# All loops straight, masked cross-attention and state space layer rewritten, last key's terms taken out of the products per batch

### Which function is being tuned?

```python
# layer 1: cross-attention with a mask (x0 in the kernel)
q, k, v = split(x @ Wq + bq), split(ctx @ Wk + bk), split(ctx @ Wv + bv)
scores = where(mask > 0, -1e9, q @ k.T / 4)        # 128 x 16 heads x 32 x 257
x = x + merge(softmax(scores) @ v) @ Wo + bo
# layer 2: state space layer (m0)
xc, z = split(x @ W_in.T);  xs = silu(conv3(xc));  dt = softplus(...) + 1e-5
s[t] = exp(-exp(A_log) * dt[t]) * s[t-1] + Bp[t] * dt[t] * xs[t]   # 256 channels x 16 states, 32 steps
x = x + ((C * s.sum(states) + D_param * xs) @ W_out.T) * silu(z)
# layer 4: cross-attention with sigmoid (x1)
x = x + (sigmoid(q @ k.T / 4) @ v) @ Wo.T
```

### What does the change do?

x0 is `masked_attention` now, m0 uses `begin_state_space` and a new `state_space`, x1 loses its products with the 257th key's values per batch, and all loops of all layers are unrolled. In x0 the scores contract over 64 rows in two row groups, probabilities are not divided before the weighted sum but its result is, and values and turned probabilities stay float32 in one part. In m0 the three taps of the convolution are folded into weights, TensorE forms B times dt*xs in PSUM by products over 32 rows with a matrix that holds B on a diagonal, the scan is cut into pieces of 128x1024 and reads them there, and GpSimd adds the upper 8 states to the lower 8 before TensorE sums. The core of the diff, removed lines of the rewritten functions left out:

```diff
--- before.py
+++ after.py
@@ -178,803 +176,568 @@
...
+def masked_attention(nc, d, xres, con, norm):
...
+            def split(b):
+                g, j = b // GB, b % GB
+                hi, lo = ctxp[g % 2]
+                pool.wait_ge(ctx_in[g % 2], 16 * (g // 2 + 1))
+                wait(pool, v_mm, b - 7)
+                src = ctx32[g % 2][:, j]
                 pool.tensor_scalar(hi[:, j], src, 1.0, 1.0, ALU.mult, ALU.mult).then_inc(ctx_hi, 1)
+                pool.wait_ge(ctx_hi, b + 1)
                 pool.tensor_tensor(lo[:, j], src, hi[:, j], ALU.subtract).then_inc(ctx_split, 1)
...
+            def spread(g):
                 pool.wait_ge(q_lo, g + 1)
                 wait(pool, s_mm, (g - 1) * GB)
+                wait(pool, sx_mm, g - 1)
+                for k in range(2):
+                    src = qp[k][:].rearrange("p c (j q) -> p (c j) q", q=T)
+                    pool.tensor_tensor(
+                        qbd[g % 2][k][:].rearrange("p c j h q -> p (c j) h q"),
+                        src.unsqueeze(2).to_broadcast([P, C * GB, 4, T]),
+                        con["mask4h"][:].unsqueeze(1).unsqueeze(3).to_broadcast([P, C * GB, 4, T]), ALU.mult)\
+                        .then_inc(qbd_ready, 1)
...
+            def spread_sums(g):
+                pool.wait_ge(share_done, g + 1)
+                wait(pool, sum_mm, g)
+                pool.tensor_tensor(sums[:], eye_q[:].unsqueeze(1).unsqueeze(1).to_broadcast([P, 4, GB, T]),
+                                   sm[g % 2][:].rearrange("p j s -> p s j").unsqueeze(3).to_broadcast([P, 4, GB, T]),
+                                   ALU.mult).then_inc(sums_done, 1)
+                pool.wait_ge(taken, (g + 1) * GB)
+                pool.tensor_tensor(lasts[:], eye_q[:].unsqueeze(1).unsqueeze(1).to_broadcast([P, 4, GB, T]),
+                                   plast[g % 2][:].rearrange("p j s -> p s j").unsqueeze(3).to_broadcast([P, 4, GB, T]),
+                                   ALU.mult).then_inc(lasts_done, 1)
...
+            def last_keys():
+                pe.wait_ge(last_lo, 1)
+                for h in range(C):
+                    last = products(psK[:, h * NB:(h + 1) * NB],
+                                    [part(W["k"], lambda w: w[:, cc, h * P:(h + 1) * P]) for cc in range(C)],
+                                    [part(lastp, lambda x: x[:, cc, :]) for cc in range(C)])
+                last.then_inc(kx_mm, 1)
+                for h in range(C):
+                    last = products(psV[:, h * NB:(h + 1) * NB],
+                                    [part(W["v"], lambda w: w[:, cc, h * P:(h + 1) * P]) for cc in range(C)],
+                                    [part(lastp, lambda x: x[:, cc, :]) for cc in range(C)])
+                last.then_inc(vx_mm, 1)
...
+            def last_scores(g):
+                pe.wait_ge(qbd_ready, 2 * (g + 1))
+                wait(pe, o_norm, g - 1)
+                if g == 0:
+                    pe.wait_ge(kx_lo, 1)
+                for j in range(GB):
+                    for c in range(C):
+                        last = products(psX[:, j * 4:j * 4 + 4].rearrange("p (r c) -> p c r", r=RG)[:, c, :],
+                                        [part(qbd[g % 2], lambda x: x[:, c, j].rearrange("p h q -> p (h q)"))],
+                                        [part(kxp, lambda x: x[:, c, :, g * GB + j])])
+                last.then_inc(sx_mm, 1)
...
+            def keys(b):
                 pe.wait_ge(ctx_split, b + 1)
+                if b == 0:
+                    pe.wait_ge(kx_lo, 1)
                 wait(pe, k_lo, b)
                 for h in range(C):
+                    last = products(psK[:, h * LAST:(h + 1) * LAST],
+                                    [part(W["k"], lambda w: w[:, cc, h * P:(h + 1) * P]) for cc in range(C)],
+                                    [part(ctxp[b // GB % 2], lambda x: x[:, b % GB, cc, :]) for cc in range(C)])
                 last.then_inc(k_mm, 1)
...
+            def scores(b):
+                g, j = b // GB, b % GB
+                if j == 0:
+                    pe.wait_ge(qbd_ready, 2 * (g + 1))
+                pe.wait_ge(k_lo, b + 1)
+                wait(pe, s_min, 4 * b)
+                for c in range(C):
+                    for q, k in ((0, 0), (0, 1), (1, 0)):
+                        for r in range(RG):
+                            rows = slice(64 * r, 64 * r + 64)
+                            to = r * 512 + c * LAST
+                            last = pe.matmul(psS[:, to:to + LAST],
+                                             qbd[g % 2][q][rows, c, j].rearrange("p h q -> p (h q)"),
+                                             K[b % NK][k][rows, c, :], start=(q, k) == (0, 0), stop=(q, k) == (1, 0))
+                last.then_inc(s_mm, 1)
+            def turn(b):
+                pe.wait_ge(exp_done, b + 1)
+                wait(pe, pt_first, b)
+                wait(pe, pt_second, b)
                 for kt in range(2):
+                    for s in range(4):
+                        last = pe.transpose(psT[:, kt * 512 + s * P:kt * 512 + (s + 1) * P],
+                                            prob[b % NP][:, s, kt * P:(kt + 1) * P], con["ident"][:])
+                last.then_inc(t_mm, 1)
+            def attend(b):
+                pe.wait_ge(v_out, b + 1)
+                pe.wait_ge(pt_first, b + 1)
+                pe.wait_ge(pt_second, b + 1)
+                if b % 2 == 0:
+                    wait(pe, o_ext, b // 2)
+                for kt in range(2):
+                    for c in range(C):
+                        to = (c * 2 + b % 2) * P
+                        for r in range(RG):
+                            s = r * C + c
+                            last = pe.matmul(psO[64 * r:64 * r + 64, to:to + P],
+                                             V[b % NV][:, kt, c * P + 64 * r:c * P + 64 * r + 64],
+                                             pT[b % NW][:, kt, s * P:(s + 1) * P],
+                                             start=b % 2 == 0 and kt == 0 and c == 0, stop=kt == 1, skip_group_check=True)
                 last.then_inc(pv_mm, 1)
+            last_keys()
+            xnT(0)
+            keys(0)
+            queries(0)
+            keys(1)
+            last_scores(0)
+            for b in SLOTS:
+                g, j = b // GB, b % GB
+                batch(scores, b)
                 if j == 0:
+                    group(output, g - 2)
+                batch(keys, b + 2)
+                if j == 1:
+                    group(queries, g + 1)
+                if j == 2:
+                    group(denominators, g - 1)
+                if j == 3:
+                    group(last_scores, g + 1)
+                batch(turn, b - 1)
+                batch(values, b)
                 if j == 0:
+                    group(xnT, g + 1)
+                batch(attend, b - 2)
...
+            def take_pT(b):
+                act.wait_ge(t_mm, b + 1)
+                wait(act, pv_mm, b - NW + 1)
+                act.activation(pT[b % NW][:, 0, :], psT[:, 0:512], ACT.Copy).then_inc(pt_first, 1)
...
+            def minima(b):
+                g, j = b // GB, b % GB
+                dve.wait_ge(placed, b + 1)
+                dve.wait_ge(s_mm, b + 1)
+                for s in range(4):
+                    dve.tensor_tensor_reduce(prob[b % NP][:, s, 0:LAST], psS[:, s * LAST:(s + 1) * LAST],
+                                             masked[g % 2][:, j, :], -SC, lastv[g % 2][:, j, s:s + 1], ALU.add, ALU.min,
+                                             nm[b % NP][:, s:s + 1]).then_inc(s_min, 1)
+            def take_pT(b):
+                dve.wait_ge(t_mm, b + 1)
+                wait(dve, pv_mm, b - NW + 1)
+                dve.tensor_copy(pT[b % NW][:, 1, :], psT[:, 512:1024]).then_inc(pt_second, 1)
...
+            def normalise(g):
+                dve.wait_ge(sum_mm, g + 1)
+                dve.wait_ge(o_ext, 2 * g + 2)
+                dve.wait_ge(vx_done, 1)
+                dve.tensor_tensor(term[:].rearrange("p c j t -> p (c j) t"), psM[:, 256:512].rearrange("p (n t) -> p n t", t=T),
+                                  vx[:, g].rearrange("p c j -> p (c j)").unsqueeze(2).to_broadcast([P, C * GB, T]), ALU.mult)\
+                    .then_inc(term_done, 1)
+                dve.wait_ge(term_done, g + 1)
+                row = oT[g % 2][:].rearrange("p c j t -> p (c j t)")
+                dve.tensor_tensor(row, row, term[:].rearrange("p c j t -> p (c j t)"), ALU.add).then_inc(term_added, 1)
+                dve.wait_ge(term_added, g + 1)
+                dve.tensor_tensor(row, row, psA, ALU.mult).then_inc(o_norm, 1)
...
         def run(eng, body):
-            body(0)
-            with eng.Fori(1, LASTI) as i:
+            for i in range(LASTI + 1):
                 body(i)
-            body(LASTI)
...
+            def last_term(i, gp):
                 g = i * 2 + gp
-                wait_apart(pool, vxr_in[gp], (i + 1) * 64, pool_passed)
```

(194 more changed lines are left out.)

1492 lines of the change are left out of this document (510 added, 982 removed).

### Where does the old version spend its time?

The page is one execution under the profiler, slowest core; times in us unless marked ns, Lnnn a source line. Parts: engine busy times, 40 slices in busy tenths (PEclk is TensorE's granted clock), DMA queues, the critical chain, the costliest instruction groups (busy, mean ns, idle before and its releaser), DMA issues. The chain is left out here.

```text
span 3518.9 us, 90993 instructions
## 1 busy us (share of the span) xinstructions
PE 2720.3 (77%) x31804; PEld 2189.2 (62%) x31805; DVE 2655.9 (75%) x5369; ACT 1910.5 (54%) x4496; POOL 1954.8 (56%) x1937
## 2 busy tenths in 40 slices
PE   3988898888885566665555969999998588545888
PEld 2776777777774344444443558888886466544666
DVE  4998899999996799999995367767776688663333
ACT  2666666666664544444432457777776466343333
POOL 4876777877782445555560056656663577424222
PEclk9999999999997677778777989999999799757999
DMA  4111111111100111111100021211210000252110
GB/s 131 56 48 43 46 46 54 54 53 37 54 25 12 73 49 49 49 48 48 49 24 26 1 85 55 67 54 54 67 54 26 3 2 2 69 191 83 34 35 27
DMA packets 89732, 174.17 MB, mean 49 GB/s; under 512 B 11264, under 2 KB 74784, under 8 KB 81216
## 3 DMA queue, kind: packets, MB, share of 16 engines
q1 hardware_dynamic: 84864, 156.85, 13.8%
q0 software_dynamic: 4672, 14.57, 1.2%
HBM read 156.42 MB, written 14.96 MB: 49 GB/s over the span
## 5 line engine op out<-in xcount | busy, mean ns | idle before, releaser
L1785 POOL TENSOR_TENSOR m_s<-m_bbc,m_u 128x2048 f32<-128x2048 f32 x64 | 373.2, 5845 | 340.5 <-PE m_psS L1870 185.0
L1870 PE MATMUL m_psS<-m_s,all_ident 128*128 128x256 f32 x1024 | 308.3, 468 | 201.4 <-DVE m_s L2073 201.3
L2073 DVE TENSOR_TENSOR_SCAN m_s<-m_a,m_s 128x2048 f32<-128x2048 f32 x64 | 432.5, 6779 | 0.0
L1870 PEld LDWEIGHTS m_psS<-m_s,all_ident 128*128 128x128 f32 x1024 | 240.4, 241 | 263.6 <-DVE m_s L2073 219.6
L709 ACT ACTIVATE x_prob<-x_prob,x_nm 128x257 f32<-128x257 f32 x512 | 254.4, 499 | 185.7 <-DVE x_nm L850 185.6
L380 POOL TENSOR_SCALAR x_prob<-x_prob,x_rs 128x257 f32<-128x257 f32 x512 | 246.8, 482 | 191.5 <-DVE x_rs L856 158.9
L1426 DVE SCALAR_TENSOR_TENSOR x_pTl<-x_psS,x_pTh 128x1024 f16<-128x1024 f32 x128 | 156.8, 1225 | 168.6 <-ACT x_pTh L1334 168.6
L847 DVE CUSTOM_DVE_ANT_0 x_prob<-x_psS,x_masked,x_prob 128x256 f32<-128x256 f32 x512 | 217.5, 481 | 22.2 <-DVE x_prob L842 21.6
L1971 ACT ACTIVATE m_a<-m_dt,m_rate 128x248 f32<-128x248 f32 x512 | 205.7, 489 | 17.4 <-DVE m_s L2073 9.1
L2997 ACT ACTIVATE e1t_g<-e1t_psH,e1t_bias 128x128 f32<-128x128 f32 x312 | 88.9, 368 | 195.8 <-PE e1t_psH L2946 195.7
L1114 POOL TENSOR_TENSOR x_qbdh<-x_qh,all_mask4h 128x1024 f16<-128x1024 f16 x32 | 60.6, 1893 | 213.9 <-DVE x_ql L1407 213.9
(11 more groups left out here) (524 smaller groups left out, 11571.4 us busy)
## 6 DMA issues: line engine op xcount, KB each, us to landing
x_ctx<-in_ctxT SPq DMA_DIRECT2D x32, 1028.0 KB, 5.5
m_bbc<-m_b SPq DMA_DIRECT2D x16, 2048.0 KB, 7.1
x_ctx<-in_ctxT SPq DMA_DIRECT2D x32, 1024.0 KB, 5.9
x_mraw<-in_mask SPq DMA_DIRECT2D x128, 128.5 KB, 2.7
e1r_stage<-in_L_ffn_w SPq DMA_DIRECT2D x16, 1024.0 KB, 5.1
e_rows<-e1r_pad POOLq DMA_DIRECT2D x1, 5070.0 KB, 19.7
e1t_row<-e_rows SPq DMA_DIRECT2D x39, 130.0 KB, 2.1
all_xres<-in_x SPq DMA_DIRECT2D x1, 4096.0 KB, 15.1
```

The source lines that it names most:

```text
L1785: pool.tensor_tensor(S[q][:], Bbc[c % 2][:, q % 2 * HS:(q % 2 + 1) * HS, :], u[c % U][:, q // 2, :].unsqueeze(1).to_broadcast([P, HS, ST]) ...
L1870: last = pe.matmul(out[:, h * ST:(h + 1) * ST], con["ident"][:], S[q][:, m, :], start=q % 2 == 0 and m == 0, stop=q % 2 == 1 and m == HS - 1)
L2073: dve.tensor_tensor_scan(states, A[q][:].rearrange("p n t -> p (n t)"), states, 0.0, ALU.mult, ALU.add)\
```

### What were the times without the change?

| what | before |
|---|---|
| time, median of 3 runs | 3528.89 us |
| time of the profiled execution, taken as its span | 3518.9 us |
| TensorE matmul / weight load busy | 2720.3 us (77%) / 2189.2 us (62%) |
| VectorE busy | 2655.9 us (75%) |
| ScalarE busy | 1910.5 us (54%) |
| GpSimd busy | 1954.8 us (56%) |
| granted TensorE clock, most slices | 0.9 or more; 0.6 to 0.7 in the state space layer |
| layer norm statistics that open x0, m0, f0, x1, a1, e1 start at | 17.9, 1105.1, 1872.4, 2026.0, 2721.2, 3068.5 us |

### What did the forecast say?

Each layer had its own limit: x0 TensorE and VectorE, m0 VectorE (mostly scans), x1 TensorE. Gains of 220 (x0), 150 (m0), 25 (x1) and 15 us (loops elsewhere) sum to 410 us, giving 3120 us, range 3020 to 3260.

### Did it help?

Faster: a run takes 15.1% less time than it did.

The changed kernel takes 3002.64 us (median of 4 runs, 3001.12 to 3009.68) against 3538.26 us before (median of 4 runs: the three of the table above and one of 3547.62 us). The ratio is 0.849, with a 95% interval of 0.844 to 0.854.

A forecast was written before the change was run, and what follows sets the result against it.

The forecast's parts named there:

- less 50 us of ramp: In m0, a deduction of 50 us for ramp from the gain over 16 steps, leaving a gain of 150 us.
- a step of 30 us in place of 42: In m0, each of 16 steps was to take 30 us in place of 42; less ramp, a gain of 150 us.
- 25 us of scans at 3.1 us each: In m0, eight scans of 1024 a step at 3.1 us, as GpSimd keeps much SBUF work: 25 us on VectorE.
- 5 of other VectorE work: In m0, 5 us of VectorE work a step besides scans were to remain of some 13.
- 15 us elsewhere: Outside x0, m0 and x1, the unrolled loops were to give 15 us, an estimate.
- Its 220 us: In x0, the gain: 240 us from faster batches, less some 20 for a longer start.
- a batch at 6.4 us against 8.3: In x0, a batch was to take 6.4 us in place of 1065/128 = 8.3, gaining 240 us.
- 6.1 were counted: In x0, TensorE was to need 6.1 us of work a batch, VectorE about 5.5.
- 0.9 were counted: In x0, the float32 weighted sum was put at 0.9 us a batch in place of 1.3, by estimate.
- 20 us were taken off: In x0, some 20 us deducted from the 240 us gain for a longer start.
- forecast 25: In x1, two products and their change-over were to go, 0.2 us a batch: a gain of 25 us.

### Why was the prediction wrong?

The forecast was a gain of 410 us, and the profiled executions differ by 517 us. Layer by layer, the state space layer m0 was short by 79 us, the straight loops of a1 and e1 by 19, x0 by 6, and the rest by 3. Another 10 us lie in the starting point: the forecast started from the median of 3528.89 us, and the profiled execution before took 3518.9.

**What made the kernel faster.** Two layers give 455 of the 517 us. In m0 (-229 us) the main cause is that VectorE's scans and GpSimd's products no longer contend. With the old kernel's GpSimd product cut to an eighth (and seven of eight states left at zero), m0 fell by 219 us and the median scan of 2048 from 6.74 to 4.42 us; on full data, before, a scan with no GpSimd product beside it took 4.42 us too. With the new kernel's scan turned back to two SBUF operands, m0 rose by 124 us, the mean scan of 1024 from 2.27 to 3.07 us, and GpSimd's work a step from 19.7 to 34.7 us. The other 106 us remained in that run; no run splits them. They go with less work on VectorE: its step held 40.8 us before, 27.3 with the operand turned back, and 21.2 after.

In x0 (-226 us) three parts can be told apart, if they add up. Straight loops alone gave 57.5 us in the old kernel. Contracting scores over 64 rows in two groups gives 58 us, since over all 128 rows x0 took that much longer. The other 110 us are what is left by subtraction, from the fewer parts, the later division and the waits that went with them; no run splits them. Straight loops gave 33 us more in a1 and e1. The last key's terms gave x1 its 26 us, since straight loops alone left x1 at 696.4 us.

**m0, the step that failed: "less 50 us of ramp".** The forecast counted a step of 30 us in place of 42, over 16 steps, some 200 us, and took 50 us off as ramp, with no row behind it. The steps were near: the 15 from the first read-out of the summed states to the last took 42.4 us each before and 28.2 after, 212 us together. The start was not longer but shorter. From the statistics to the first scan it took 74.9 us before and 66.5 after, and from there to the first read-out 50.4 and 39.9; from the last read-out to the end 6.7 and 8.7. So the ramp, start and tail together, was charged at 50 us and measured at 17 us of gain, which is 67 of the 79 us. Why the start got shorter, no run splits.

**m0, a right size for a wrong reason.** The step of 30 us was built as 25 us of scans at 3.1 us each, slowed by GpSimd, and 5 of other VectorE work. The scans took 2.27 us, as only one operand was left in SBUF. The 3.1 was the right price for a scan with both in SBUF, as the run with the operand put back showed (3.07). VectorE then had 318.72 / 15 = 21.2 us of work a step, and 7 us of waiting that the forecast had left out filled the gap, so that the size came out near by luck. The longest waits were on TensorE, as this list of waits after the change shows, from 1000 to 1380 us (total us, times, longest):

```profile
PE m_psD L1675 <- DVE m_s L1848: 40.5, 25, 3.6
...
DVE m_o L1864 <- PE m_psS L1596: 26.6, 13, 3.6
DVE m_psS L1854 <- PE m_psS L1687: 24.3, 13, 2.4
```

The scan hardly waits (2.2 us in all), but each engine stops for the other once or twice a step. With the scans at 3.1 us again the step was not 30 but 35.8 us, and GpSimd set it, busy 520 of 538 us: the same contention had made its instructions on 128x512 two to five times as long (1.16 to 2.63 us and 0.62 to 3.09 us). The forecast had priced the contention on VectorE alone.

The Trainium skill states in "SBUF — State Buffer", section "Who interferes with whom", that a VectorE instruction with two SBUF inputs contends with a GpSimd instruction that reads SBUF, and that one with at most one SBUF input does not, outside the two-port modes. The scans here agree: 2.25 to 2.29 us with one SBUF operand, and 2.26 to 4.38 us with two.

**The loops: "15 us elsewhere".** This term was too small: a1 and e1 gave 34 us in the changed kernel and 33 us with the loops alone. That x0 would gain by its loops too stood nowhere in the forecast. Its 220 us were reached by pricing a batch at 6.4 us against 8.3, and the 8.3 held the 57.5 us of the loops.

**x0 came out by two errors that offset each other; x1 came out.** A batch of x0 takes 6.35 us, forecast 6.4, with TensorE setting it: 6.3 us of work where 6.1 were counted, of it 1.02 us (602.69 to 603.71 in the timeline) for the float32 weighted sum where 0.9 were counted. But a batch before took (1082.6 - 57.0) / 127 = 8.08 us, from the first score product of the first batch to that of the last. The 8.3 of the forecast was a window divided by 128, and the window held the start and the end. So the batches gave 219 us, not 240; start and end, for which 20 us were taken off, gave 7 more. That the layer lost 226 us, forecast 220, is luck to that extent. Products of 64 rows did overlap as they did in x1 before. In "TensorE: Matmul & The Clock Gate", section "Why this matters for your kernels", the Trainium skill says that products in distinct row groups run concurrently; the timeline here agrees, with two per 0.11 us against two per 0.22 us over all rows. x1 lost 26 us, forecast 25.

### What carries over to other kernels?

Before pricing a VectorE instruction beside a busy GpSimd, count its SBUF operands: a scan with one in PSUM ran at 2.27 us where the same one with two took 3.07 in the mean. Price GpSimd's side as well: its work a step rose from 19.7 to 34.7 us and became the longest. When an engine's work falls by half, look for the engine that it hands results to and add the waits; the sum of one engine's work is then no longer the step. Take a step's length from one step to the next, not from a window that holds the start and the end, and price the start by what its first steps really hold. Give the loops a term of their own in each layer: written out they gave 57.5 us in one cross-attention, and nothing in the other, where TensorE was busy 99% of the time.

### What was not expected of the hardware?

The two row groups overlap even when the program does one group's three products and then the other's: x0 took 865.7 us against 861.6 us.

The granted clock falls within each of the 15 steps of m0 in the changed kernel. In the step shown here TensorE waits 2.48 us for a scan and then runs slowly for some 7 us:

```profile
1192.73 0.55 PE L1675 MATMUL m_psD<-m_bd2h,m_ut0h 32*128 32x512 f16 x2 [2.48 <-DVE m_s L1848]
...
1196.60 0.42 PE L1596 MATMUL m_psX<-m_xnh,m_wt1h 128*128 128x256 f16 x1
1196.81 0.42 PE L1596 MATMUL m_psX<-m_xnl,m_wt1h 128*128 128x256 f16 x1
...
1201.21 0.27 PE L1596 MATMUL m_psX<-m_xnh,m_wt1h 128*128 128x256 f16 x1
1201.32 0.27 PE L1596 MATMUL m_psX<-m_xnl,m_wt1h 128*128 128x256 f16 x1
```

The windows of the same stretch give the clock itself:

```profile
1192.70:1199.50 6.80, 6.77 (x33) 3.54 (x33) 5.02 (x3) 3.87 (x9) 5.83 (x6) 0.51 0.01 2
1200.00:1218.00 18.00, 17.85 (x130) 12.30 (x128) 13.01 (x8) 13.12 (x30) 12.35 (x9) 1.00 0.00 1
```

The same product starts every 0.21 us at 0.51, the lower level of 1.2 GHz, and every 0.11 us at 1.00. That is about 3.4 us of TensorE's time in a step of 28.2 us, an estimate from half of the 6.8 us; the mean clock of 0.88 over the 15 steps gives the same. Whether the step would shrink by it was not tried.
